# Every contraction tile of two layers split into two 64-row halves with an accumulator each

## The edit

Every 128-row tile becomes two matmuls of 64 rows, in turn on rows 0 to 63 and 64 to 127, each half into its own PSUM bank. The order of the two halves flips after each odd half (the square), so the halves alternate throughout. ScalarE copies one bank out, VectorE adds the other, and ScalarE applies the Relu. Layer 0 is done one chunk at a time, always between two units of the chunk before. Two spare banks take the place of four; x of chunks 4 and 5 is loaded separately, of 6 to 15 in pairs as before.

```diff
-BEHIND = [(1,), (2,), (3,)] + [(c + 1, c + 2) if c % 2 else () for c in range(PICKED - 1, CH - 2)] + [(CH - 1,), ()]
-L0_AT = [5, 0, 3, 4] + [3] * (CH - 4)
+L0_AT = [5, 0, 3, 3] + [2] * (CH - 5)
+LOADS = [(PICKED,), (PICKED + 1,)] + [(c, c + 1) for c in range(JOINT, CH - 1, 2)] + [(CH - 1,)]
...
-        acc0 = [bank(f"acc0_{n}") for n in range(2)]
-        acc1 = [bank(f"acc1_{n}") for n in range(2)]
-        h1_ps = [bank(f"h1_ps{n}") for n in range(M1)]
+        acc0 = [bank(f"acc0_{half}") for half in range(2)]
+        acc1 = [[bank(f"acc1_{n}_{half}") for half in range(2)] for n in range(2)]
+        spare = [bank(f"spare{n}") for n in range(2)]
+        h1_ps = spare + acc1[CH % 2]
...
+        def halves(squares):
+            return (1, 0) if squares % 2 else (0, 1)
...
-            for c in range(1, PICKED + 2):
+            for c in range(1, PICKED + 1):
                 gather(c, 0, GATHERS[c])
-            gather(PICKED + 2, 0, AHEAD)
+            gather(PICKED + 1, 0, AHEAD)
...
+            for n in range(len(LOADS)):
+                load(n)
+                if n + 1 < len(LOADS):
+                    for c in LOADS[n + 1]:
+                        gather(c, AHEAD if c == LOADS[n + 1][0] else 0, GATHERS[c])
+                if n + 2 < len(LOADS):
+                    gather(LOADS[n + 2][0], 0, AHEAD)
...
+            def contract0(c):
+                if c >= 1:
+                    pe.wait_ge(h_added, c)
+                for k in range(U0):
                     u = unit0(c, k)
                     pe.wait_ge(prod_ready, u + 1)
                     for n in range(2):
                         t = 2 * k + n
-                        ins = nc.tensor.matmul(acc0[c % 2][:, 0:WIDTHS[c]], w0_sum[:, t, :],
-                                               prod[:, u % RING, n, 0:WIDTHS[c]],
-                                               start=(not both and t == 0), stop=(both and t == SQUARES - 1))
+                        for half in halves(c):
+                            ins = nc.tensor.matmul(acc0[half][:, 0:WIDTHS[c]], w0_sum[half_of(half), t, :],
+                                                   prod[half_of(half), u % RING, n, 0:WIDTHS[c]], start=(t == 0),
+                                                   stop=(t == SQUARES - 1 and half != c % 2))
...
             def contract1(c, k):
                 if k == 0 and c >= 2:
-                    pe.wait_ge(cur1_ready, c - 1)
+                    pe.wait_ge(cur1_added, c - 1)
                 u = unit1(c, k)
+                squares = c + 2 if c + 1 < CH and k >= L0_AT[c] else c + 1
                 pe.wait_ge(prod_ready, u + 1)
                 for n in range(2):
                     t = 2 * k + n
-                    ins = nc.tensor.matmul(acc1[c % 2][:, 0:WIDTHS[c]], w1_sb[:, t, :],
-                                           prod[:, u % RING, n, 0:WIDTHS[c]],
-                                           start=(t == 0), stop=(t == TILES1 - 1))
+                    for half in halves(squares):
+                        ins = nc.tensor.matmul(acc1[c % 2][half][:, 0:WIDTHS[c]], w1_sb[half_of(half), t, :],
+                                               prod[half_of(half), u % RING, n, 0:WIDTHS[c]],
+                                               start=(t == 0), stop=(t == TILES1 - 1))
...
                 if c == 2:
+                    pe.wait_ge(cur1_added, 1)
                     pick(3)
+                    pe.wait_ge(x_ready[3], 4)
...
-                nc.scalar.activation(cur1[:, c % 2, 0:WIDTHS[c]], acc1[c % 2][:, 0:WIDTHS[c]], ACT.Relu
+                nc.scalar.activation(cur1[:, c % 2, 0:WIDTHS[c]], acc1[c % 2][1][:, 0:WIDTHS[c]], ACT.Copy
+                                     ).then_inc(cur1_copied, 1)
+                act.wait_ge(cur1_added, c + 1)
+                nc.scalar.activation(cur1[:, c % 2, 0:WIDTHS[c]], cur1[:, c % 2, 0:WIDTHS[c]], ACT.Relu
                                      ).then_inc(cur1_ready, 1)
...
+            def add_cur1(c):
+                dve.wait_ge(cur1_copied, c + 1)
+                nc.vector.tensor_tensor(cur1[:, c % 2, 0:WIDTHS[c]], acc1[c % 2][0][:, 0:WIDTHS[c]],
+                                        cur1[:, c % 2, 0:WIDTHS[c]], ALU.add).then_inc(cur1_added, 1)
+            def add_behind(u):
+                for n in range(1, CH):
+                    if unit0(n, U0) + RING - 1 == u:
+                        add_h(n)
+                for n in range(PICKED - 2, CH - 1):
+                    if unit1(n, U1 - 1) + RING - 1 == u:
+                        add_cur1(n)
```

More of the change, by code:

```diff
@@ L29 @@
 PICKED = 4
+JOINT = 6
 GATHERS = [6] + [10] * 15 + [7]
@@ L67 @@
 TILES1 = POS * HB
-BEHIND = [(1,), (2,), (3,)] + [(c + 1, c + 2) if c % 2 else () for c in range(PICKED - 1, CH - 2)] + [(CH - 1,), ()]
-L0_AT = [5, 0, 3, 4] + [3] * (CH - 4)
+L0_AT = [5, 0, 3, 3] + [2] * (CH - 5)
 AHEAD = 4
+LOADS = [(PICKED,), (PICKED + 1,)] + [(c, c + 1) for c in range(JOINT, CH - 1, 2)] + [(CH - 1,)]
+LOAD_OF = {c: n for n, load in enumerate(LOADS) for c in load}
 ES = 3
@@ L117, in tower @@
         e = sb("e", [P, ES, max(GATHERS) * D])
-        x_pair = [nc.dram_tensor(f"x_pair{m}", [FR, sum(WIDTHS[2 * m:2 * m + 2])], F32, kind="Internal").ap()
-                  if 2 * m >= PICKED else None for m in range((CH + 1) // 2)]
+        x_rows = [nc.dram_tensor(f"x_rows{n}", [FR, sum(WIDTHS[c] for c in load)], F32, kind="Internal").ap()
+                  for n, load in enumerate(LOADS)]
         x = sb("x", [P, XS, POS, 2 * NC])
@@ L129, in tower @@
         y_sb = sb("y_sb", [1, B])
-        acc0 = [bank(f"acc0_{n}") for n in range(2)]
-        acc1 = [bank(f"acc1_{n}") for n in range(2)]
-        h1_ps = [bank(f"h1_ps{n}") for n in range(M1)]
+        acc0 = [bank(f"acc0_{half}") for half in range(2)]
+        acc1 = [[bank(f"acc1_{n}_{half}") for half in range(2)] for n in range(2)]
+        spare = [bank(f"spare{n}") for n in range(2)]
+        h1_ps = spare + acc1[CH % 2]
         h2_ps = acc0
[L135 to L139, removed]
+        y_ps = acc0[0]
+        warm_ps = acc1[0][1]
+        h0_ps = acc1[1] + spare
+        x_ps = [acc1[1] + spare + acc1[0][:1], acc0 + acc1[1] + spare[:1], spare[::-1] + acc1[1] + spare[1:],
+                spare + acc1[0] + spare[:1]]
         ids_in = sem("ids_in")
@@ L161, in tower @@
         contracted = sem("contracted")
+        h_copied = sem("h_copied")
+        cur1_copied = sem("cur1_copied")
+        h_added = sem("h_added")
+        cur1_added = sem("cur1_added")
         h_ready = sem("h_ready")
@@ L174, in tower @@
         block = ctx.enter_context(nc.Block())
[L178 to L190, removed]
         def unit0(c, k):
-            return place[c, k]
-        def squares_unit(group):
-            return place["squares", group[0]]
+            return k if c == 0 else U0 + 1 + (c - 1) * (U0 + 1 + U1) + L0_AT[c - 1] + k
         def unit1(c, k):
-            return place[c, U0 + k]
-        def first_layer_done(c):
-            return max(unit0(c, U0 - 1), squares_unit(group_of[c])) + 1
+            return U0 + 1 + c * (U0 + 1 + U1) + k + (U0 + 1 if c + 1 < CH and k >= L0_AT[c] else 0)
         def half_of(c):
             return slice(HALF, P) if c % 2 else slice(0, HALF)
+        def halves(squares):
+            return (1, 0) if squares % 2 else (0, 1)
         def pair_at(c):
@@ L221, in stored_of, with slot_of, loaded_of, row_at @@
             return 16 * sum(PARTS + (1 if has_tail(n) else 0) for n in range(c % ES, c + 1, ES) if n >= PICKED)
-        def loaded_of(m):
-            return 16 * (m // XS)
+        def slot_of(c):
+            return c // 2 % XS
+        def loaded_of(c):
+            return 16 * sum(1 for load in LOADS if load[0] <= c and slot_of(load[0]) == slot_of(c))
+        def row_at(c):
+            return sum(WIDTHS[n] for n in LOADS[LOAD_OF[c]] if n < c)
         def spread_of(c):
@@ L252, in _ @@
                 sp.wait_ge(gathered[c % ES], gathered_of(c))
-                rows = x_pair[c // 2][:, pair_at(c):pair_at(c) + WIDTHS[c]]
+                rows = x_rows[LOAD_OF[c]][:, row_at(c):row_at(c) + WIDTHS[c]]
                 for r in range(PARTS):
@@ L281, in gather, with load @@
                     ).then_inc(gathered[c % ES], 16)
-            def load_pair(m):
-                chunks = range(2 * m, min(2 * m + 2, CH))
-                for c in chunks:
+            def load(n):
+                first = LOADS[n][0]
+                for c in LOADS[n]:
                     pool.wait_ge(x_stored[c % ES], stored_of(c))
-                pool.wait_ge(prod_ready, unit1(2 * (m - XS) + 1, U1 - 1) + 1)
+                if first // 2 >= XS:
+                    pool.wait_ge(prod_ready, unit1((first // 2 - XS) * 2 + 1, U1 - 1) + 1)
+                at = pair_at(first)
                 for a in range(POS):
                     pool.indirect_dma_start(
-                        out=x[:, m % XS, a, 0:sum(WIDTHS[c] for c in chunks)], out_offset=None,
```

(80 more changed lines are left out.)

## The computation

```python
e = jnp.stack([tbl_f[ids[:, f]] for f in range(39)], axis=1)          # 512 x 39 x 16
...
z0 = jnp.einsum('bid,bjd->bdij', x0, x0).reshape(B, D, F0 * F0)
cur0 = jax.nn.relu(jnp.einsum('bdk,kl->bld', z0, W0))                 # L = 128
next_h, direct0 = jnp.split(cur0, 2, axis=1)
z1 = jnp.einsum('bid,bjd->bdij', x0, next_h).reshape(B, D, F0 * Fk)   # Fk = 64
cur1 = jax.nn.relu(jnp.einsum('bdk,kl->bld', z1, W1))
z = jnp.sum(jnp.concatenate([direct0, cur1], axis=1), axis=-1)
h = jnp.concatenate([z, dense_ctx], axis=1)
h = jnp.maximum(h @ W_top1 + b_top1, 0.0)
h = jnp.maximum(h @ W_top2 + b_top2, 0.0)
y = h @ W_top3
```

## Baseline

| | |
|---|---|
| time, median of 3 | 429.09 us (428.59 to 430.36) |
| profiled execution | 429.08 us, span 427.2 us |
| granted TensorE clock | 0.998 |
| TensorE matmul busy | 419.7 us, 98% |
| TensorE weight loads busy | 202.7 us, 47% |
| VectorE / ScalarE / GpSimd busy | 289.3 / 39.1 / 260.4 us |
| TensorE idle for the first squares of chunks 4 and 5 | 1.2 us, once |
| x load, issue to landing | 5.5 us median, 3.5 to 8.5 |

### Its profile

How to read it: one execution, slowest core, us unless ns; L and a number is a source line. 1 busy time by engine, 2 the same in 40 slices (tenths; PEclk the granted TensorE clock), 3 DMA queues, 4 the chain that set the end, 5 groups by cost and what they waited for, 6 DMA issues and landing times.

```text
span 427.2 us, 3177 instructions
## 1 busy us (share of the span) xinstructions
PE 419.7 (98%) x1140; PEld 202.7 (47%) x1140; DVE 289.3 (68%) x280; ACT 39.1 (9%) x73; POOL 260.4 (61%) x204
## 2 busy tenths in 40 slices
PE   8999999998999999999999999999999999999997
PEld 3675646543444444444444444444444444454555
DVE  3237485675887777777787778787777778766500
ACT  1231201100010000000000010000000000000122
POOL 5778888887886888688868887788866006000000
PEclk9999999999999999999999999999999999999999
DMA  4721451066375435650567056623564057003000
GB/s 136 187 66 17 88 97 16 5 122 232 50 135 133 156 37 100 144 191 13 105 110 246 13 97 105 192 72 54 102 160 157 9 95 173 0 2 61 0 1 2
DMA packets 24183, 39.28 MB, mean 92 GB/s; under 512 B 6330, under 2 KB 13158, under 8 KB 24039
## 3 DMA queue, kind: packets, MB, share of 16 engines
q10 hardware_dynamic: 9648, 17.19, 21.8%
q0 software_dynamic: 9776, 17.90, 14.8%
q1 hardware_dynamic: 4742, 3.99, 3.5%
HBM read 21.86 MB, written 1.01 MB: 54 GB/s over the span
## 4 chain that ended last, share of the span: by engine, by line
PE 74%; POOL 17%; issue 5%; DMA 2%; DVE 0%; ACT 0%; DVEq 0%; POOLq 0%
PE acc L355 53%; POOL e L278 16%; PE acc L326 16%; PE acc L377 2%; PE h_ps L367 2%; PE acc L335 2%; DMA x<-x_pair,index_sb 2%; POOL x L289 1%; DMA starts_sb<-table_starts 1%; PE acc L386 0%; POOL rows_sb L297 0%; DVE prod L552 0%; DVE zin_b L585 0%; ACT cur L486 0%; ACT h_sb L497 0%
## 5 line engine op out<-in xcount | busy, mean ns | idle before, releaser
L355 PE MATMUL acc<-prod,w_sb 128*128 128x512 f32 (+3 forms) x680 | 277.8, 568 | 0.5 <-DVE prod L572 0.5
L572 DVE TENSOR_TENSOR prod<-x,h 128x1024 f32<-128x1024 f32 (+3 forms) x170 | 196.7, 1161 | 69.8 <-PE acc L355 51.9
L278 POOL DMA_INDIRECT e<-table,rows_sb x163 | 209.0, 1282 | 49.6 <-issue 47.8
L355 PEld LDWEIGHTS acc<-prod,w_sb 128*128 128x128 f32 x680 | 128.7, 190 | 148.5 <-issue 142.2
L326 PE MATMUL acc<-prod,w_sum 128*128 128x512 f32 (+3 forms) x204 | 85.1, 572 | 1.5 <-ACT x L505 1.3
L540 DVE TENSOR_TENSOR prod<-x 128x1024 f32<-128x1024 f32 (+3 forms) x51 | 57.8, 1160 | 34.9 <-ACT x L505 20.1
L289 POOL DMA_INDIRECT x<-x_pair,index_sb x35 | 50.4, 1441 | 47.2 <-issue 23.9
L326 PEld LDWEIGHTS acc<-prod,w_sum 128*128 128x128 f32 x204 | 38.0, 190 | 46.9 <-issue 42.9
L486 ACT ACTIVATE cur<-acc 128x512 f32<-128x512 f32 (+3 forms) x17 | 9.7, 572 | 204.8 <-PE acc L355 196.6
L465 ACT ACTIVATE h_direct<-acc 128x512 f32<-128x512 f32 (+3 forms) x17 | 9.7, 572 | 135.2 <-PE acc L326 100.6
L585 DVE TENSOR_REDUCE zin_b<-cur 128x32 f32<-128x512 f32 (+3 forms) x17 | 11.0, 647 | 12.5 <-ACT cur L486 12.5
(11 more groups left out here) (27 smaller groups left out, 41.7 us busy)
## 6 DMA issues: line engine op xcount, KB each, us to landing
h<-h_direct ACTq DMA_DIRECT2D x48, 256.0 KB, 6.1
h<-h_direct ACTq DMA_DIRECT2D x12, 240.0 KB, 5.7
e<-table,rows_sb POOLq DMA_INDIRECT x163, 3.2
w_sb<-w SPq DMA_DIRECT2D x1, 1280.0 KB, 9.2
x_pair<-e SPq DMA_DIRECT2D x36, 24.4 KB
h<-h_direct ACTq DMA_DIRECT2D x4, 160.0 KB, 3.7
x<-x_pair,index_sb POOLq DMA_INDIRECT x35, 5.5
wt_sb<-wt SPq DMA_DIRECT2D x1, 512.0 KB, 7.6
```

Source lines behind the costliest of these rows:

```text
L278: pool.indirect_dma_start(out=e[:, c % ES, k * D:(k + 1) * D], out_offset=None, in_=table, in_offset=bass.IndirectOffsetOnAxis(ap=rows_sb[ ...
L355: ins = nc.tensor.matmul(acc1[c % 2][:, 0:WIDTHS[c]], w1_sb[:, t, :], prod[:, u % RING, n, 0:WIDTHS[c]], start=(t == 0), stop=(t == TILES1 ...
L572: nc.vector.tensor_tensor(prod[:, u % RING, :, 0:WIDTHS[c]], x_at(c)[:, a, :].unsqueeze(1).broadcast_to([P, 2, WIDTHS[c]]), h[:, c % 2, 2 ...
```

## On the chip

Change in run time: +2.1%.

| | before | after |
|---|---|---|
| time, median | 429.72 us (428.59 to 430.36) | 438.9 us (438.47 to 439.34) |
| ratio, 95% interval | | 1.021 (1.0175 to 1.0245) |
| profiled execution, span | 429.08 us, 427.2 us | 438.47 us, 436.6 us |
| TensorE matmul busy | 419.7 us | 421.3 us |
| granted TensorE clock | 0.998 | 0.987 |

Slower by about 9 us. TensorE is busy for only 1.6 us more, so most of the loss is time in which it has nothing to do. The first view is TensorE's list of waits after the change: what waited for whom, us in total, how often, the longest.

A forecast was written before the change was run, and what follows sets the result against it. TensorE was taken to bound the kernel, its matmuls busy for 419.7 of 427.2 us. From 429.1 us, less 6.8 saved, plus 3.5 for added steps and 2.5 for the late load, came 428.3 us, range 422.5 to 434.

The forecast's parts named there:

- The late load: Five GpSimd loads more delay the load of chunks 6 and 7 to about 140 us; TensorE waits 2 to 3 us.
- What an idle of TensorE costs: At the load of chunks 6 and 7: a TensorE wait of 2 to 3 us, once, with no clock term.
- Halves stream like full tiles, and two chunks take 0.4 us less: On TensorE, two chunks become 53 full slots, 45.5 us, 0.4 us less; six such pairs give 2.4 us.
- The rival that every half would show its weight load: About 0.1 us exposed in each of 901 TensorE passes, about 518 us; slower by over 0.5% overall had chance 0.32.
- The lone squares: Five chunks whose 64-row square ran alone on TensorE save about 0.65 us each, 3.2 us in all.
- The wait of 1.2 us for x of chunks 4 and 5: TensorE's wait of 1.2 us should go, since chunk 4 is loaded alone.
- The added steps: Copy, add and Relu cost 1.0 us at the end, 1.0 at the first h, 1.5 before chunk 3's pick.
- The end: At the kernel's end, a copy of 0.45 us and an add like it cost 1.0 us.

## Review

### Why the prediction was wrong

The prediction was 428.3 us, about level; measured were 438.9. The main cause of the slowdown is one late load: by loading x (the gathered rows of a chunk of samples, spread over 128 partitions) of chunks 4 and 5 separately, the change puts five GpSimd loads more ahead of the joint load of chunks 6 and 7. That load began at 143.94 us instead of 133.55, TensorE idled 6.24 us for it and then ran 2.89 us longer at half clock. With the load of 4 and 5 joint again and all else of the change kept, the time fell to 431.0 us, 0.2% above the kernel before (ratio 1.0017, 0.9994 to 1.004).

- *The late load, put at 2 to 3 us, once.* This is the step that failed. The mechanism was right and the term too small: the idle alone was 6.24 us. The forecast had the load begin at 140 us, 6.4 us late, for five more issues; it began 10.39 us late. Five issues took 7.64 us (74.52 to 82.16), and the five of the joint load in the kernel before had taken as much, 7.73 (133.55 to 141.28). The separate load of chunk 5 waits 2.01 us for its own store, 1.7 more than the usual gap of 0.30. The other 1.0 us is a slower pace of the remaining issues. From the load's first issue to chunk 6's first contraction it then took 9.96 us: the first product needs three of the five x blocks, and the third was issued at 146.43 us and landed 5.9 us later, with the DMA engines 0.84 busy. TensorE wanted chunk 6 at 147.66 us (153.90 - 6.24). The forecast's 140 us and 5.5 us to land end before that, so its 2 to 3 us did not follow from the terms it gave; with the measured 9.96 us a start at 140 gives 2.3.
- *What an idle of TensorE costs.* The forecast counted the idle alone and put the clock at nothing; this is the second miss. After the idle the granted clock was 0.50 until about 159 us, and layer 0 of chunk 6 took 8.04 us where chunk 8 took 5.15. With TensorE kept busy on matmuls of zeros through the idle, the clock stayed at 1.00 and this layer 0 took 5.42 us. Idle and clock together, 9.1 us, are nearly all of the 9.4 us between the spans.
- *Halves stream like full tiles, and two chunks take 0.4 us less.* Right: 45.49 us for two chunks against 45.89. The rival that every half would show its weight load (518 us) did not come about. The Trainium skill (TensorEngine Tiling (Array Packing), section Key Properties) says that tiles run independently and that only a change of tiling mode drains the engine. The trace agrees: two chunks of 53 half pairs run at 0.858 us a pair (45.49/53), with no gap at the flips. In the last chunk, where MLP matmuls of 128 rows stand between halves, the work from layer 0 of chunk 16 to the last contraction took 44.23 us against 43.84 for the same units before (42.12 and one unit of 1.72).
- *The lone squares, put at 0.65 us saved each.* Half of it: chunk 2, from its layer 0 to the next pick (the matmuls that spread x of chunks 0 to 3), took 21.90 us against 22.23, 0.33 less, and the same stretch of chunk 1 10.68 against 10.99. An odd number of halves stands there before the pick, so one has no partner; that this is where the rest went was not tested.
- *The wait of 1.2 us for x of chunks 4 and 5 goes.* Right; TensorE's list of waits after the change does not have it.
- *The added steps (copy, add and Relu of an accumulator), 3.5 us.* Near in sum, elsewhere in part. The first contraction of layer 1 began 0.7 us later. The pick of chunk 3 did not wait, as its wait is for chunk 0's add; layer 0 of chunk 2 did begin 2.15 us later than before, after waits of 0.5 and 1.3 us, since ScalarE takes x of chunk 2 only after the first chunk's add. By the point where TensorE wanted chunk 6, costs and savings were even: two units into chunk 5, at 147.66 us, as before (149.37 after three units, less one of 1.72).
- *The end, put at 1.0 us.* The copy, the add and the Relu cost that: from the copy's start to the reduction 1.50 us against 0.47. But the 16 small MLP matmuls behind took 2.83 us against 1.94, at a clock of 0.66 against 1.00, so the end cost 1.9 us. With x of chunks 4 and 5 loaded jointly again these matmuls took 3.44 us at 0.51, so this cost is no part of the late load.

From chunk 6 on the terms close: 6.24 + 2.89, less 5 x 0.4 for the five pairs of chunks, plus 0.4 in the last chunk and 1.9 at the end, is 9.4 us.

GpSimd's timeline after the change has the two separate loads, each with the gather issue behind it:

```profile
74.52 0.95 POOL L288 DMA_INDIRECT x<-x_rows,index_sb  x1 [0.35 <-issue]
...
82.16 1.16 POOL L275 DMA_INDIRECT e<-table,rows_sb  x1 [0.30 <-issue]
...
100.71 0.94 POOL L288 DMA_INDIRECT x<-x_rows,index_sb  x1 [2.01 <-DMA x_rows<-e]
...
108.67 1.41 POOL L275 DMA_INDIRECT e<-table,rows_sb  x1 [0.30 <-issue]
```

The tail of the profile after shows the clock at the end as a row of the stretches on TensorE (length, busy, clock, DMA share, GB/s), and the kernel before the other:

```profile
431.40:434.20 2.80, 2.80 (x19) 0.66 0.00 0
```

```profile
422.90:424.80 1.90, 1.90 (x18) 1.00 0.00 0
```

What stays open: the gain of the halves, taken alone, was not timed with the old end and start. The kernel with the joint load put back gives only the sum of gain and added steps, about nothing.

### What to carry to other kernels

When a change to the busiest engine also reorders the issues of another queue, lay that queue out by time up to each deadline: start, waits for stores, and landing of the last block that the first consumer needs. GpSimd, busy for 60% of the span, had only some 4 us of slack at the one deadline that mattered: a shift of 10.4 us there was 6.2 us of idle on the bounding engine. Count an idle of TensorE of several microseconds with the half clock behind it, which added almost half as much again here.

### What the runs showed of the hardware that was not expected

Half clock came after quite different idles. After 6.24 us of idle the next 5.1 us ran at 0.50; after 8.87 us, with chunks 6 and 7 loaded separately, the next 5.2 us at 0.50; and with the joint load of 4 and 5, 1.53 us of idle behind full work was followed by 0.56 over 2.9 us. An idle of 1.25 us, in the kernel with matmuls of zeros, was followed by 1.00. These matmuls held the clock at 1.00 through the first idle and behind it, yet most of the 2.9 us did not come back; in the one execution that was profiled the next load was late in its turn.

GpSimd's issues are faster where VectorE rests. In the changed kernel VectorE idled from 142.77 to 152.53 us, and the five issues of the joint load took 0.93 to 0.94 us each. The same five in the kernel before, with VectorE busy for 5.29 of 7.73 us, took 0.94 to 1.48. With the idle filled by matmuls of zeros, two issues in an unbroken 14 us of VectorE work took 3.70 us each. In all five traces seven issues took over 2 us (2.56 to 3.70), and each begins in a stretch of 10 us or more in which VectorE never paused for over 0.15 us; other such stretches have none. What holds the issues up was not tested.
